# An attention and tree-routed kernel: gathers held until the bias strip has landed, leaf work moved to earlier slots, and part of the bias added by VectorE

### Which function is being tuned?

```python
xn = layernorm(x)                                  # (4, 512, 128)
# branch 1: 16 heads of width 8, with a bias by relative position
scores = einsum('bhqd,bhkd->bhqk', q, k) * scale + compute_bias(N, N, table)
attn_out = (softmax(scores) @ v) @ w_proj.T + b_proj
# branch 2: four hard-routed trees of depth 8 (q, k, v, f)
def _fff(x, nw, nb, w1, b1, w2, b2, act):
    for _ in range(8):
        logit = (x * nw[node]).sum(-1) + nb[node]
        node = 2 * node + 1 + (logit > 0)
    leaf = node - 255
    h = act(einsum('bsd,bsdl->bsl', x, w1[leaf]) + b1[leaf])     # 16 hidden units
    return einsum('bsl,bsld->bsd', h, w2[leaf]) + b2[leaf]
y = xn2 + softmax(q(xn2) @ k(xn2).T / sqrt(128)) @ v(xn2)
out = x + attn_out + y + f(y)
```

### Which lines change?

GpSimd waits for the strip's semaphore `d_u` before its first gather. ACT issues its loads without waiting for x. DVE decides the k tree before it waits for the strip, and the twelve leaf units that stood in the prologue are gone from there. The 160 leaf units of the early tiles are spread over 18 slots instead of 148 over 22, so the route of the f tree comes before slot 20 instead of slot 24, and twelve slots follow it. The f tiles' leaf units stand in slots 26 to 29, half a tile each, with their tokens copied to PSUM. For heads 10 to 15 (slots 20 to 31) DVE adds the bias of the first 512 columns in place in PSUM; ACT's exponential waits for that. The order of some steps inside a slot changes on PE, ACT and DVE.

```diff
-LEAF_SLOTS = 22
-BEFORE = 12
+LEAF_SLOTS = 18
 ROUTE_AT = LEAF_SLOTS + 2
+LAST_HIDDEN_AT = ROUTE_AT + 6
+BIAS_BY_DVE = ROUTE_AT // 2
...
+            pool.wait_ge(S["d_u"], 16)
             for n in range(4):
                 fetch_in(n)
                 fetch_out(n)
...
+            def add_bias(head):
+
+                dve.wait_ge(S["st"], 2 * head + 1)
+                row = strip[:, head, 0:NQ]
+                both = bank(ST_B[0]).rearrange("p (i q) -> p i q", q=NQ)
+                V.tensor_tensor(both, both, bass.AP(tensor=row.tensor, offset=row.offset, ap=[row.ap[0], [P, 2], [1, NQ]]),
+                                ALU.add).then_inc(S["st_sb"], 1)
...
             def slot(t):
+                if t % 2 == 0 and BIAS_BY_DVE <= t // 2 < H:
+                    add_bias(t // 2)
+                if t % PER_GROUP == PER_GROUP - 1 and t // PER_GROUP + 1 < NG:
+                    max_rest(t // PER_GROUP + 1)
                 if t + LEAD < UNITS:
                     row_max(t + LEAD)
-                if t % PER_GROUP == PER_GROUP - 1 and t // PER_GROUP + 1 < NG:
-                    max_rest(t // PER_GROUP + 1)
...
             queries_rest(0)
+            decide("k")
+            keys_rest(1)
             dve.wait_ge(S["zeroed"], 2)
             dve.wait_ge(S["d_u"], 16)
             row_max(0)
-            decide("k")
-            keys_rest(1)
+            keys_rest(2)
             row_max(1)
-            row_max(2)
-            keys_rest(2)
-            row_max(3)
             numbers("k")
             queries_rest(1)
             decide("v")
+            row_max(2)
+            keys_rest(3)
+            row_max(3)
             row_max(4)
-            leaf_in(0, 0, 4, quarter(XB, 0))
-            keys_rest(3)
-            row_max(5)
-            leaf_in(0, 4, 4, quarter(XB, 0))
-            row_max(6)
-            leaf_in(0, 8, 4, quarter(XB, 0))
             numbers("v")
-            for u in range(7, LEAD):
+            for u in range(5, LEAD):
                 row_max(u)
...
+            last_tokens = ps[:, HB, NQ:NS].rearrange("p (t c) -> p t c", c=P)
+            V.tensor_copy(last_tokens, y[:])
...
-            for t in range(ROUTE_AT, HALF_HEADS):
+            for t in range(ROUTE_AT, HALF_HEADS + PER_GROUP):
                 slot(t)
-            leaf_in(EARLY_TILES, 0, LW, y[:, 0, :])
-            leaf_in(EARLY_TILES + 1, 0, LW // 2, y[:, 1, :])
-            for t in range(HALF_HEADS, HALF_HEADS + PER_GROUP):
-                slot(t)
-            leaf_in(EARLY_TILES + 1, LW // 2, LW // 2, y[:, 1, :])
+                if 0 <= t - LAST_HIDDEN_AT < 2 * QT:
+                    i, part = divmod(t - LAST_HIDDEN_AT, 2)
+                    leaf_in(EARLY_TILES + i, part * LW // 2, LW // 2, last_tokens[:, i])
...
             A.activation(warm[:, 0:1], nc.const_aps.tensor(1.0, (P, 1), F32), ACT.Sqrt)
-            act.wait_ge(S["d_x"], 16)
             act.dma_start(nodes[:], nw).then_inc(S["d_n"], 16)
...
-                act.wait_ge(S["st"], t + 1)
+                if half == 0 and head >= BIAS_BY_DVE:
+                    act.wait_ge(S["st_sb"], head - BIAS_BY_DVE + 1)
+                else:
+                    act.wait_ge(S["st"], t + 1)
...
-                    T.matmul(ps[:, b_, i * NQ:(i + 1) * NQ], ks[HR * j:HR * j + HR, g, k * P:(k + 1) * P],
-                             qa[HR * j:HR * j + HR, g % 2, :], start=i == 0, stop=False)
-                if half == 0:
+                    last = T.matmul(ps[:, b_, i * NQ:(i + 1) * NQ], ks[HR * j:HR * j + HR, g, k * P:(k + 1) * P],
+                                    qa[HR * j:HR * j + HR, g % 2, :], start=i == 0,
+                                    stop=half == 0 and i == 1 and head >= BIAS_BY_DVE)
+                if half == 0 and head < BIAS_BY_DVE:
                     for i in range(2):
                         last = T.matmul(ps[:, b_, i * NQ:(i + 1) * NQ], ident, strip[:, head, i * P:i * P + NQ],
                                         start=False, stop=i == 1)
-                else:
+                elif half == 1:
...
             pe.wait_ge(S["q_split"], 1)
             scores(0)
+            follow("k")
+            keys(2)
             scores(1)
-            follow("k")
-            scores(2)
-            keys(2)
-            scores(3)
             numbers("k")
```

More of the change, by code:

```diff
@@ L64, in leaf_units @@
 def leaf_units(s):
-    n = EARLY_TILES * LW - BEFORE
-    return [divmod(BEFORE + c, LW) for c in range(s * n // LEAF_SLOTS, (s + 1) * n // LEAF_SLOTS)] if s < LEAF_SLOTS else []
+    n = EARLY_TILES * LW
+    return [divmod(c, LW) for c in range(s * n // LEAF_SLOTS, (s + 1) * n // LEAF_SLOTS)] if s < LEAF_SLOTS else []
 READY = {n: s + 1 for s in range(LEAF_SLOTS) for n, _ in leaf_units(s)}
@@ L162, in build @@
             "ln_xn ln_xn2 xnT_ps xnTr_ps xnT_sb xnTr_sb xn2T_ps xn2T_sb logit bit path leaf id_ps idx_sb k_ps q_ps v_ps k_high "
-            "q_high k_split q_split v_sb sc mx mxc qa_ps qa_high qa_split st ex pv og_sb tr norm attT_ps attT_sb proj "
+            "q_high k_split q_split v_sb sc mx mxc qa_ps qa_high qa_split st st_sb ex pv og_sb tr norm attT_ps attT_sb proj "
             "red hid_ok mul1 mul2 paired scaled fold fold_sb s2 m2 e2 t2 t2c rden2 o2 y_sb yT_ps yT_sb g_act f_fold "
@@ L400, in slot @@
                     row_max2(1)
-                if t == SCORES2_AT + 5:
+                if t == SCORES2_AT + 4:
                     dve.wait_ge(S["e2"], QT)
@@ L611, in slot @@
                 n = SCALED_IN.get(t)
+                if t in FOLD_OUT and t < ROUTE_AT:
+                    fold_out(FOLD_OUT[t])
+                if t % PER_GROUP == PER_GROUP - 1 and t // PER_GROUP + 1 < NG:
+                    max_high(t // PER_GROUP + 1)
                 if n is not None:
@@ L624, in slot @@
                     keys_first2(1)
+                if t % PER_GROUP == PER_GROUP - 2 and t // PER_GROUP + 1 < NG:
+                    max_copies(t // PER_GROUP + 1)
                 if t < HALF_HEADS:
                     exps(t)
-                if t % PER_GROUP == PER_GROUP - 2 and t // PER_GROUP + 1 < NG:
-                    max_copies(t // PER_GROUP + 1)
-                    max_high(t // PER_GROUP + 1)
                 g, step = divmod(t - PER_GROUP, PER_GROUP)
@@ L636, in slot @@
                     scale(n)
-                if t in FOLD_OUT:
-                    fold_out(FOLD_OUT[t])
             max_copies(0)
@@ L643, in _ @@
                 slot(t)
+            for t in range(ROUTE_AT, ROUTE_AT + 3):
+                if t in FOLD_OUT:
+                    fold_out(FOLD_OUT[t])
             fold_out(LAST_EARLY)
@@ L849, in slot @@
                     scores_t(t)
-                if t % PER_GROUP == PER_GROUP - 2 and t // PER_GROUP + 1 < NG:
-                    max_rows(t // PER_GROUP + 1)
                 g, step = divmod(t - PER_GROUP, PER_GROUP)
@@ L863, in slot @@
                     fold_rest(FOLD_REST[t])
+                if t % PER_GROUP == PER_GROUP - 2 and t // PER_GROUP + 1 < NG:
+                    max_rows(t // PER_GROUP + 1)
                 if t in FOLD_FIRST:
@@ L880, in _ @@
             logits("v", xn2T)
-            scores(4)
+            scores(2)
             pe.wait_ge(S["k_split"], 3)
             keys(3)
-            scores(5)
             follow("v")
-            scores(6)
+            scores(3)
+            scores(4)
             numbers("v")
```

### What did one profiled run look like?

The page is one execution under the profiler, slowest core; times in us unless marked ns, Lnnn a source line. Parts: engine busy times, 40 slices in busy tenths (PEclk is TensorE's granted clock), DMA queues, the critical chain, the costliest instruction groups (busy, mean ns, idle before and its releaser), DMA issues.

```text
span 194.3 us, 2618 instructions; the slowest of 8 cores (184.1 to 194.3 us)
## 1 busy us (share of the span) xinstructions
PE 147.7 (76%) x850; PEld 101.1 (52%) x850; DVE 102.0 (52%) x537; ACT 68.9 (35%) x194; POOL 63.7 (33%) x62
## 2 busy tenths in 40 slices
PE   5979100049969998869978889499769698987995
PEld 1244000015336696657866766378559454643694
DVE  2697000064798766959699396457500420943700
ACT  3453100021241643366266252726730043251800
POOL 3006100000700785688089943406400043002200
PEclk9999755555896579999999999969999999555699
DMA  4849999500799255849949998000000029960000
GB/s 98 208 92 243 303 318 341 202 2 0 225 293 289 89 170 178 323 151 318 296 134 312 248 295 272 0 0 2 2 0 3 0 36 376 285 201 0 0 14 17
DMA packets 7918, 30.77 MB, mean 158 GB/s; under 512 B 944, under 2 KB 4448, under 8 KB 4832
## 3 DMA queue, kind: packets, MB, share of 16 engines
q0 software_dynamic: 3456, 26.05, 41.9%
q1 hardware_dynamic: 3296, 3.17, 6.5%
q10 hardware_dynamic: 1152, 1.38, 3.2%
HBM read 30.44 MB, written 0.16 MB: 157 GB/s over the span
## 4 chain that ended last, share of the span: by engine, by line
PE 58%; DMA 18%; ACT 12%; DVE 6%; issue 3%; ACTq 1%; DVEq 0%
DMA strip<-bias_t 14%; PE ps L810 10%; PE ps L774 9%; ACT g L580 6%; PE ps L824 5%; PE ps L791 5%; PE ps L770 4%; PE ps L937 4%; PE ps L747 4%; PE ps L777 3%; DMA bias_t<-pt 2%; PE ps L666 2%; ACT pt L569 2%; DVE ps L371 2%; DMA acc<-in_x 2%
## 5 line engine op out<-in xcount | busy, mean ns | idle before, releaser
L216 POOL TENSOR_TENSOR g<-g,act_h 128x640 f32<-128x640 f32 x22 | 27.2, 1256 | 56.5 <-ACT act_h L585 37.4
L357 DVE CUSTOM_DVE_ANT_0 g<-g,ps 128x128 f32<-128x128 f32 x160 | 44.8, 341 | 0.0
L371 DVE CUSTOM_DVE_ANT_0 ps<-ps,strip 128x512 f32<-128x512 f32 x32 | 22.2, 696 | 42.4 <-PE ps L747 21.7
L198 POOL DMA_INDIRECT g<-in_w1b,idx x12 | 11.9, 995 | 59.2 <-DVE idx L331 57.5
L580 ACT ACTIVATE g<-g,act_h 128x128 f32<-128x128 f32 x72 | 22.2, 392 | 0.1
L774 PE MATMUL ps<-strip,cst 128*128 128x256 f32 x64 | 21.5, 466 | 0.0
L694 PE MATMUL ps<-bits,cbt 128*128 128x256 bf16 (+1 forms) x16 | 4.1, 389 | 22.3 <-DVE bits L325 22.1
L569 ACT ACTIVATE pt<-ps 128x512 f32<-128x512 f32 x16 | 9.5, 596 | 24.6 <-PE ps L774 23.8
L747 PE MATMUL ps<-ks,qs 32*128 32x512 f32 x32 | 17.1, 540 | 1.3 <-DVE maxes L371 1.3
L770 PE MATMUL ps<-qa,ks 32*128 32x256 f32 x64 | 17.7, 360 | 0.3 <-DVE qa L348 0.3
L357 DVE DVE_READ_ACCUMULATOR2_ANT hid<- 128x1 f32 x192 | 15.3, 80 | 0.0
(11 more groups left out here) (136 smaller groups left out, 233.0 us busy)
## 6 DMA issues: line engine op xcount, KB each, us to landing
strip<-bias_t SPq DMA_DIRECT2D x1, 2480.0 KB, 27.7
nodes<-in_nw ACTq DMA_DIRECT2D x1, 512.0 KB, 3.7
acc<-in_x SPq DMA_DIRECT2D x1, 256.0 KB, 3.0
wk_s<-in_wk ACTq DMA_DIRECT2D x1, 256.0 KB, 5.2
wq_s<-in_wq ACTq DMA_DIRECT2D x1, 256.0 KB, 5.6
g<-in_w1b,idx POOLq DMA_INDIRECT x12, 8.6
g<-in_w2b,idx POOLq DMA_INDIRECT x12, 9.8
cst<-in_cf SPq DMA_DIRECT2D x1, 130.0 KB, 3.1
```

Source lines behind the costliest of these rows:

```text
L198: pool.indirect_dma_start(out=buf[n % bufs][:], out_offset=None, in_=src[:, :], in_offset=bass.IndirectOffsetOnAxis(ap=idx[:, n:n + 1], ax ...
L216: G.tensor_tensor(w, w, act_h[:, n, first:first + count].unsqueeze(2).to_broadcast([P, count, P]), ALU.mult).then_inc(S["mul2"], 1)
L357: last = V.tensor_tensor_reduce(out=w[:, k, :], in0=w[:, k, :], in1=tokens, scale=1.0, scalar=g1[slot][:, LW * P + k:LW * P + k + 1], op0= ...
L371: V.tensor_tensor_reduce(out=b_, in0=b_, in1=strip[:, h, P * qt:P * qt + NS], scale=1.0, scalar=HIGHEST, op0=ALU.add, op1=ALU.min, accum_o ...
```

### How long did it take before?

| what | value |
|---|---|
| median of 3 runs | 197.46 us (196.57 to 198.06) |
| the profiled execution | 196.14 us; span of its slowest core 194.3 us |
| spans of the 8 cores | 184.1 to 194.3 us |
| PE busy | 147.7 us (76%) |
| DVE busy | 102.0 us (52%) |
| ACT busy | 68.9 us (35%) |
| POOL busy | 63.7 us (33%) |
| gathers: from issue to landing, w1 / w2 | 8.6 / 9.8 us |

### What did the forecast say?

The prediction took the strip's transfer to bound the kernel up to slot 0 and TensorE the leaf stage. Stages of 42, about 87, about 20 and 18 us gave a span of 167 us and a time of 169 us, range 160 to 180.

### What happened to the run time?

The kernel now needs 11.3% less time.

| what | before | after |
|---|---|---|
| median | 197.76 us (196.57 to 198.33) | 175.35 us (174.83 to 176.50) |
| ratio after / before | | 0.8871, 95% interval 0.8796 to 0.8946 |
| profiled execution, span of the slowest core | 196.14, 194.3 us | 175.17, 173.4 us |
| spans of the 8 cores | 184.1 to 194.3 us | 165.2 to 173.4 us |
| strip: from issue to landing, slowest core | 27.7 us | 14.2 us |

The kernel became 22.4 us faster. The page of the changed kernel has these lines where the earlier trace rows stood. Under them are the new addition's wait and the line of the strip's transfer.

A forecast was written before the change was run, and what follows sets the result against it.

The forecast's parts named there:

- The strip, near 25 us: Strip's transfer before slot 0: with the gathers held back it lands near 25 us, 14 us earlier; its own bytes about 9.9 us.
- Slot 0 near 42 us: End of the first stage: earlier strip, key tree ahead of it, twelve leaf units gone; start near 42 instead of 60.9 us.
- The leaf stage, 87 us: Leaf slots, bound by TensorE: four slots fewer, worth 7 to 9 us, bring 96.10 us to about 87.
- The twelve slots, 20 us: Slots 20 to 31: 24.6 us, less 8 for six heads' bias, plus at most 4 for DVE's additions, about 20.
- The tail, 18 us: After the last slot: 20.9 us before, loses half a leaf tile, so 18 us.
- The way to slower: Strip slow even alone, landing near 37 us; gathers starting 21 us later starve leaf slots: about 204 us; slower, chance 0.05.

### Why the prediction came out on the right side, and which of its steps failed

The prediction was 169 us, 160 to 180, against 175.35 us measured: the time is in the range, 6 us above the forecast. Its span of 167 us was a sum of four stages, 42 to slot 0, 87 of leaf slots, 20 behind the route and 18 of tail; the slowest core's 173.4 us were 45.8, 82.3, 26.4 and 18.9. That the time is in the range is in part luck, as two misses offset each other: the new order inside the slots, which the sum gave nothing, took off 11 to 14 us, and the slots behind the route took 6 us more than forecast. Without the order the time would have been some 186 to 189 us, an estimate.

**The main cause.** The kernel became faster mainly because gathers that wait leave the DMA engines to the bias strip, and because the steps inside a slot are ordered anew. The first took the strip's transfer from 27.7 to 14.2 us on the slowest core. The kernel before with this wait alone took 184.07 us instead of 198.02, and the changed kernel without it 187.85 instead of 175.35. The second is seen best with the leaf work over 22 slots, as before the change: the leaf stage took 84.7 us instead of 96.1 with the same matmuls, and with the old order put back it took 98 us and the kernel 183.65 us (181.19 to 185.66) instead of 169.96. Against these gains the additions on VectorE cost 9.6 us: with the bias of all heads left to TensorE the kernel took 165.77 us.

**The strip, near 25 us: right in its mechanism.** It was priced from the time of its own packets, 9.9 us (10.1, as its 2480 KB are 2.54 MB), plus some latency. It landed between 23.6 and 28.4 us by core, 27.6 on the slowest.

**Slot 0 near 42 us: 3.8 us too early for the slowest core.** By core it came at 38.8 to 46.6 us. Two things were not in the sum. With ScalarE's loads no longer held back, x landed 5.4 to 7.6 us after its issue instead of 2.7 to 3.4, on every core. The strip was still issued in the same range as before, 10.9 to 13.4 us for 10.7 to 13.2, because the small bias transfer ahead of it took 1.5 to 2.0 us instead of 4.2 to 6.1. And the four cores of one die, the slowest among them, show waits of 2.8 to 4.9 us in all between 32 and 41 us that the profile puts down to another core or an unknown queue. No run explains them.

**The leaf stage, 87 us: near the 82.3 measured, for the wrong reason.** The step said that the stage is bound by TensorE and loses four slots, worth 7 to 9 us. Four slots are worth 2.4: with 22 slots it took 84.7 us. What shortened it was the order: TensorE had been idle 14.2 of 96.1 us, mostly waiting for ScalarE to empty a PSUM bank or to copy maxima, and those waits are nearly gone.

**The twelve slots, 20 us: this step failed.** The additions were priced at 4 us at most, six times their own 0.7 us, and the matmuls that they replace at a gain of 8. With the additions the twelve slots took 26.39 us at a granted clock of 0.63, with identity matmuls 18.67 us at the full clock: the exchange cost 7.7 us. An addition's price is its wait for its turn, not its run time. In the last six slots sixteen leaf units of 0.27 us stand between two additions on VectorE, a head takes about 5 us, and these slots took 12.6 us on every core, against 8.4 without additions. With the additions kept and idle matmuls given to TensorE they took 12.6 us too, at clocks from 0.82 to 1.00, so 4.2 us are the queue's. In the first six slots TensorE ran short of work, its clock fell to the lower level, and 32 value matmuls on the slowest core took 3.5 us instead of 1.9; with the idle matmuls these slots kept the full clock and took 11.7 instead of 13.8 us, so at least 2.1 us are the clock's. The step's base was off as well: its 16.40 us for eight slots were read on a core with a clock of 0.76, where six other cores took 12.3 to 12.9 us at the full clock.

**The tail, 18 us: 18.9 measured, for the wrong reason.** The step took 20.9 us and let half a leaf tile go. The 20.9 us were measured at a clock of 0.78; six other cores of the kernel before took 17.1 to 17.4 us at the full clock with that leaf work, and with the bias left to TensorE it took 17.1 us without it. So the tail goes by the clock.

**The way to slower: it didn't happen.** Late gathers were to starve the leaf slots. With the wait alone added to the kernel before, the leaf stage lasted 96.2 us, where it had lasted 96.1.

### What carries over to other kernels?

Before work is moved from one engine to another, look at what the receiving engine does in that very stretch: here VectorE is busy 61% of the span and TensorE 79%, yet in the last slots VectorE's queue set the pace, and a step of 0.7 us on the path stood behind 4.3 us of leaf work. Putting the additions ahead of that work was not tried. An engine that idles in short gaps inside a stage which it seems to bind is worth a list of its waits: a new order of the same steps was worth about as much here as holding back the gathers. A big transfer of small packets on the path of everything deserves the DMA engines alone, if what is held back isn't needed before it lands.

### What did the runs show of the hardware that was not expected?

What a transfer loses beside gathers depends on its packet size and on how much of it is left when they start. With the gathers not held back, one core moved 352 packets of the strip and 408 of the gathers in the same 10 us, nearly one for one, but 0.43 and 3.10 MB. On that core 1.67 of the strip's 2.54 MB had moved before the gathers' first packet, and it took 28.1 us; on another core of the same execution 2.20 MB had moved, and it took 14.0. In the kernel before, one core had moved 2.34 MB by then and took 15.3 us, and the others 1.4 to 1.6 MB and 26.4 to 27.9 us. Holding the gathers back made all cores alike: the strip landed within 23.6 to 28.4 us.

A quarter fewer matmuls shortened TensorE's busy time by only 1.5 us: 78 matmul records took 16.05 us busy at a granted clock of 0.63, 103 took 17.51 us at 1.00.
